# A transformer block pair on one core: separate chunk stages against items between the steps of attention

## The chip, the cores and the metric

One core of one Trainium2 chip. The metric is the device time of one execution in microseconds (us): the median of the runs, lower is better. TensorE (PE) multiplies into PSUM, VectorE (DVE), ScalarE (ACT) and GpSimd (POOL) compute on SBUF and PSUM, SyncE (SP) issues nearly all DMAs. Each engine takes its instructions in program order; waits are on semaphores.

## The reference

The input x has 4 batches of 1024 positions and 128 features. Four blocks add to it in turn:

```python
x = x + attn_a(layernorm(x), ...)   # 16 heads of 8, ALiBi bias, no mask
x = x + ffn(layernorm(x), ...)
x = x + attn_b(layernorm(x), ...)   # q, k, v through a 64-wide latent, rope on half of q and k, causal
x = x + ffn(layernorm(x), ...)      # the same weights again
```

`ffn` is a dense layer 128 to 512 with bias, a butterfly of nine stages, bias, exact gelu, another butterfly of nine stages, a dense layer 512 to 128 and two biases. Scores are scaled by 1/sqrt(8); `attn_a` adds -|i - j| / 2^head, `attn_b` masks j > i. Both end in a 128 x 128 projection.

## The kernel before

**Folding.** The butterflies are linear, so GpSimd multiplies them into the dense weights once (`butterflies`, L978; results WUP, WDNT, BEFF), and TensorE folds the latent weights of attn_b into WB (L1155). Both results are used behind attention 0 only.

**Phases.** The program is a row of stages, and after each of them all five engines meet in `end_phase` (L201): CA (normalize x, project q, k, v of layer 0), attention 0, CB (output projection, ffn, norm, projections of layer 1), attention 1, CC (output projection, ffn, output). A chunk is half a batch, 512 positions; there are eight of them.

**Chunk stages** (`Chunks`, L212). `slots` runs the chunks in a software pipeline of three: while `first` does output projection and statistics, `second` does the ffn and `third` the projections. q and k are split in two parts of float32r (SPL) and written to DRAM (`qs`, `ks`, L676), since attention wants them with heads on partitions. PSUM has eight banks, four for each parity of chunk.

**Attention** (`Attention`, L685). A unit is one batch and four heads, 16 units. A step is one block of 128 keys against 512 queries for four heads: 16 steps a unit in attention 0, 12 in attention 1 (causal). Per step TensorE does the scores of the next step (L778, diagonal blocks add a bias or mask with L760), ScalarE the exps (L865, two a step, out of two pairs of PSUM banks), TensorE the weighted sum (L801, bank 7). Softmax needs each row's maximum first: it is taken from a separate product of q and k (L818), 128 queries by up to 512 keys, one PSUM bank each, called a piece; VectorE reduces it (L903). A unit has 64 pieces in attention 0 and 48 in attention 1. The maxima are negated, split, transposed (`rows`) and written as extra rows into QA by SyncE (`maxima`, L950; DMA QA<-MT), one unit ahead. `plan` (L712) spreads the pieces of the next unit over the steps, some before the weighted sum and some behind it. Pieces, `rows` and `out` (transpose of the result, divide by the sum into O) use three side banks in turn (`side_bank`, MAX_SLOTS = 3): TensorE may be three items ahead of VectorE, in one order. An attention begins with the pieces of its first unit and LEAD = 20 more, with nothing beside them.

**Loads.** `load_unit` (L931) brings q and k of a unit from DRAM to 16 or 32 partitions, 1 MB in six DMAs and two small ones. Four units fit. SyncE issues the first two (EARLY) in `chunks_sp` (`between`, L657) before the stores of the last chunk, signals the phase in `attention_sp` (L962), waits for all stores (L964), and issues the other two. Later units are loaded four ahead.

## Time and profile before

| | us |
|---|---|
| median of 3 runs | 1795.57 |
| lowest, highest | 1794.9, 1801.07 |
| the profiled execution, timed | 1795.79 |
| its span (first to last instruction) | 1793.8 |
| mean granted TensorE clock, share of full | 0.92 |
| PE busy | 1575.4 (88%) |
| DVE busy | 1225.6 (68%) |
| ACT busy | 927.4 (52%) |
| POOL busy | 248.1 (14%) |

Busy time is the union of an engine's instructions; ends of matmuls are modelled, so a busy PE is not PE at its peak. PEld is the weight load of TensorE, which overlaps matmuls. In a timeline, brackets give the engine's idle time before a row and what ended it; "issue" is time with no wait that the profile shows. SPq is SyncE's queue, where a row's time is that of issuing, not of moving the data.

### The profile page before, as it was taken

What the parts mean: (1) busy time and instruction counts of PE and PEld (TensorE: products, weight loads), DVE (VectorE), ACT (ScalarE), POOL (GpSimd) and SP (SyncE); (2) the same over time, 40 slices, a digit from 0 to 9 for tenths busy, and PEclk for the clock granted to TensorE, in tenths of its full rate; (3) what the DMA queues carried; (4) which work ended last, traced back from release to release, by engine and by line L of the source; (5) the groups of instructions that cost most, each with busy time, mean ns of one, the idle gap of its engine ahead of it and who ended that gap; (6) DMA issues with size and microseconds to landing.
All of it is one profiled execution on the core that took longest, in us unless ns stands there. A gap on an engine that the chain in (4) does not pass through costs nothing.

```text
span 1793.8 us, 31214 instructions
## 1 busy us (share of the span) xinstructions
PE 1575.4 (88%) x12796; PEld 794.4 (44%) x12796; DVE 1225.6 (68%) x2573; ACT 927.4 (52%) x1136; POOL 248.1 (14%) x282
## 2 busy tenths in 40 slices
PE   3459699999999999999986894859999999999788
PEld 2234244444444444444423562525555555554366
DVE  3329488888888888888802773737777777777133
ACT  1300466666666666666673331035555655556543
POOL 2319983000000000000002441000000000000021
PEclk8655799999999999999997997569999999999999
DMA  8532131000000000000000112100100101000001
GB/s 154 224 102 87 61 97 49 25 22 23 22 23 23 23 24 25 25 26 2 2 2 1 55 64 105 67 21 30 41 33 36 41 29 41 34 27 2 2 18 30
DMA packets 32285, 77.03 MB, mean 43 GB/s; under 512 B 4768, under 2 KB 16304, under 8 KB 27616
## 3 DMA queue, kind: packets, MB, share of 16 engines
q1 hardware_dynamic: 29360, 65.08, 10.6%
q0 software_dynamic: 2784, 9.96, 1.8%
q8 instruction: 101, 1.65, 0.4%
q14 instruction: 40, 0.33, 0.1%
HBM read 55.10 MB, written 20.01 MB: 42 GB/s over the span
## 4 chain that ended last, share of the span: by engine, by line
PE 66%; DVE 14%; SPq 8%; ACT 5%; DMA 4%; issue 2%; POOL 1%; DVEq 0%; ACTq 0%; POOLq 0%
PE PS L801 20%; PE PS L818 18%; PE PS L778 10%; PE PS L760 8%; DVE MX L903 8%; ACT WORK L865 4%; PE PS L324 3%; DMA QA<-MT 3%; PE PS L832 2%; DVE WORK L591 2%; DMA ks<-SPL 1%; SPq L1050 1%; SPq L943 1%; SPq L676 1%; SPq L936 1%
## 5 line engine op out<-in xcount | busy, mean ns | idle before, releaser
L903 DVE TENSOR_REDUCE MX<-PS 128x1 f32<-128x512 f32 (+3 forms) x1792 | 1026.4, 627 | 298.4 <-PE PS L760 184.0
L865 ACT ACTIVATE WORK<-PS 128x1024 f32<-128x1024 f32 (+3 forms) x896 | 786.8, 931 | 510.3 <-PE PS L760 359.2
L818 PE MATMUL PS<-KA,QA 50*128 50x512 f32 (+3 forms) x1792 | 607.8, 478 | 31.1 <-SPq L962 22.2
L818 PEld LDWEIGHTS PS<-KA,QA 50*128 50x128 f32 x1792 | 277.4, 193 | 425.9 <-DVE MX L903 366.8
L801 PE MATMUL PS<-WORK,V 128*9 128x512 f32 (+3 forms) x3584 | 430.4, 552 | 1.0 <-ACT WORK L865 0.9
L778 PE MATMUL PS<-QA,KA 50*128 50x512 f32 (+3 forms) x1792 | 337.8, 417 | 67.0 <-DMA QA<-MT 41.9
L778 PEld LDWEIGHTS PS<-QA,KA 50*128 50x128 f32 x1792 | 169.2, 187 | 141.0 <-ACT WORK L865 80.9
L760 PE MATMUL PS<-MASK,HALVES 64*128 64x128 bf16 x2048 | 188.0, 226 | 0.0
L760 PE MATMUL PS<-DIST,HALVES 64*128 64x128 bf16 x2048 | 168.1, 225 | 0.0
L517 POOL TENSOR_TENSOR RS<-VE,HALF 128x4 f32<-128x4 f32 x32 | 32.5, 1017 | 726.9 <-DVE VE L584 726.9
L985 POOL TENSOR_TENSOR WORK<-WORK 128x256 f32<-128x256 f32 (+1 forms) x156 | 125.6, 833 | 18.1 <-DMA WORK<-in_up_w 8.6
L760 PEld LDWEIGHTS PS<-DIST,HALVES 64*128 64x128 bf16 x2048 | 80.4, 98 | 88.5 <-issue 66.9
L760 PEld LDWEIGHTS PS<-MASK,HALVES 64*128 64x128 bf16 x2048 | 94.0, 98 | 39.4 <-issue 18.9
L1082 POOL MEMSET MX<- 128x128 f32 x1 | 0.2, 205 | 662.1 <-DVEq L203 662.1
L433 ACT COPY WORK<-PS 128x512 f32<-128x512 f32 x48 | 28.0, 584 | 122.1 <-PE PS L309 122.1
L801 PEld LDWEIGHTS PS<-WORK,V 128*9 128x9 f32 x3584 | 53.2, 88 | 78.2 <-issue 45.6
L565 DVE TENSOR_TENSOR X<-PS,X 128x512 f32<-128x512 f32 x32 | 22.1, 690 | 92.4 <-PE PS L328 71.1
L591 DVE TENSOR_SCALAR WORK<-X,MV,RS 128x128 f32<-128x128 f32 x128 | 49.1, 446 | 46.3 <-POOL RS L517 46.3
L324 PE MATMUL PS<-WORK,WUP 128*128 128x512 f32 x128 | 70.0, 662 | 8.3 <-DVE WORK L607 6.3
L309 PE MATMUL PS<-ID,WORK 128*128 128x128 f32 x192 | 34.4, 308 | 43.0 <-DVE WORK L591 38.7
L919 DVE RECIPROCAL RD<-PS 128x16 f32<-128x16 f32 x64 | 15.9, 249 | 76.8 <-PE PS L832 76.8
L363 PE MATMUL PS<-WDN,WORK 128*128 128x128 f32 x512 | 61.5, 276 | 7.0 <-ACT WORK L441 7.0
(73 smaller groups left out, 721.3 us busy)
## 6 DMA issues: line engine op xcount, KB each, us to landing
QA<-qs SPq DMA_DIRECT2D x128, 128.0 KB
KA<-ks SPq DMA_DIRECT2D x64, 256.0 KB
qs<-SPL SPq DMA_DIRECT2D x16, 512.0 KB, 2.7
ks<-SPL SPq DMA_DIRECT2D x16, 512.0 KB, 2.8
WORK<-in_up_w POOLq DMA_DIRECT2D x9, 512.0 KB, 8.9
WORK<-in_down_w POOLq DMA_DIRECT2D x9, 512.0 KB, 4.3
X<-in_x SPq DMA_DIRECT2D x4, 512.0 KB, 7.2
QA<-MT SPq DMA_DIRECT2D x128, 8.0 KB, 1.8
```

Of the source, the lines that this page charges most:

```text
L309: mm = pe.transpose(bank(j, 0)[:, t * P:(t + 1) * P], src[:, t * P:(t + 1) * P], ID[:, :])
L324: pe.matmul(bank(j, 2 + n % 2), lhs, rhs, start=True, stop=True).then_inc(c.wide_full[j], 1)
L363: mm = pe.matmul(bank(j, 1)[:, t * P:(t + 1) * P], gel[j][:, n * CH + t * P:n * CH + (t + 1) * P], WDN[:, n, :], start=(n == 0), stop=(n = ...
L591: s = nc.vector.tensor_scalar(xn[j][:, t * P:(t + 1) * P], row_of(it, j, t), MV[:, j, t, 0:1], RS[:, j, t:t + 1], ALU.subtract, ALU.mult)
L760: return pe.matmul(to, HALVES[head_rows(e, HALF_ROWS), f, :], block[head_rows(e, HALF_ROWS), f, :], start=False, stop=f == 1)
L778: mm = pe.matmul(score_banks(n)[:, e, lo:CH], KA[rows, g, pair, kb * P:(kb + 1) * P], QA[rows, g, pair, qc * CH + lo:(qc + 1) * CH], start ...
L801: mm = pe.matmul(PS[32 * h:32 * h + VW, OT_BANK, lo:CH], V[:, b, kb, (g * HG + h) * VW:(g * HG + h + 1) * VW], PR[:, t % 2, 2 * pair + e, ...
L818: mm = pe.matmul(bank_[:, 0:width], QA[rows, g, pair, qt * P:(qt + 1) * P], KA[rows, g, pair, half * CH:half * CH + width], start=True, st ...
L832: mm = pe.transpose(bank_[:, t * P:(t + 1) * P], OT[:, i, t * P:(t + 1) * P], ID[:, :])
L865: nc.scalar.activation(PR[:, t % 2, 2 * pair:2 * pair + 2, lo:CH], score_banks(n)[:, :, lo:CH], ACT.Exp).then_inc(a.exp_done, 1)
L903: nc.vector.tensor_reduce(to, bank_[:, 0:width], AX_X, ALU.max).then_inc(a.side_free, 1)
L985: nc.gpsimd.tensor_tensor(dst, a, b, f).then_inc(bfly, 1)
```

## The change

Phases go, except one meeting (`begin`) behind the first stage and its loads. `Plan` replaces both `Attention` objects and CB and CC: one list of steps over both attentions (32 units, 448 steps), and for each step two lists of items, `early` (before the weighted sum) and `late` (behind it). The pieces of attention 1's first unit are spread over the last unit of attention 0. The work of a chunk becomes items, one side bank each at most, from step 3 of the unit that follows its batch; both chunks of a batch get the same steps, so each step's list holds the item of the first chunk and then that of the second. The last batch of layer 1 differs: its first chunk starts half-way through the last unit, its second behind the last step. The folding of the butterflies' results (`widen`) is an item of step 48. side_free becomes one semaphore for each of the three banks, released by VectorE or by ScalarE, whichever reads the item. Buffers of a chunk's work lie behind those of the exps, so ROT, BEFF, q32 and gel are placed anew; MX gets a second tile MXB for attention 1. SyncE's stores of the first stage come ahead of all loads, and the four first units are loaded before `begin`.

The core of the diff:

```diff
-        def end_phase(e, n):
-
-            e.drain().then_inc(phase, 1)
-            e.wait_ge(phase, ENGINES * n)
...
+        def begin(e):
+
+            e.drain().then_inc(begun, 1)
+            e.wait_ge(begun, ENGINES)
...
+        def begin_sp(sp):
+            c = Begin
+            for n in range(NC * B):
+                b, j = divmod(n, NC)
+                for qk in range(2):
+                    sp.wait_ge(c.parts_done[j], 2 * b + qk + 1)
+                    store(sp, 0, b, j, qk, c.stored[j])
...
+            def chunk(self, layer, b, j):
+
+                u = G * (B * layer + b) + G - 1
+                t = self.first[u + 1] + 3 if (layer, b) != (1, B - 1) or j else self.first[u] + self.half(u) + 3
+                c = (layer, b, j)
+                self.late[t] += [("attended", c)]
+                self.late[t + 1] += [("project_out", c)]
+                self.late[t + 3] += [("norm", c, 0)]
+                self.late[t + 4] += [("normed", c, 0)]
+                self.late[t + 5] += [("expand", c, n) for n in range(HC)]
+                self.late[t + 7] += [("contract", c)]
+                if layer == 1:
+                    self.late[t + 8] += [("output", c)]
+                    return
+                self.late[t + 9] += [("norm", c, 1)]
+                self.late[t + 10] += [("normed", c, 1)]
+                self.late[t + 12] += [("turn", c, 0, 0), ("turn", c, 0, 1)]
+                self.late[t + 14] += [("turn", c, 1, 0), ("turn", c, 1, 1)]
+                self.late[t + 15] += [("store", c, 0)]
+                self.late[t + 16] += [("values", c)]
+                self.late[t + 17] += [("store", c, 1)]
...
+                    elif kind == "expand":
+                        n = item[2]
+                        if n == 0:
+                            A.wait_used(pe, "normed", c, 0)
+                            A.wait_used(pe, "widen", 1)
+                        mm = pe.matmul(bank_, WUP[:, n * P:(n + 1) * P], Buffers.xt[j], start=True, stop=True)
+                    elif kind == "contract":
+                        for n in range(HC):
+                            A.wait_used(pe, "expand", c, n)
+                        for t in range(CT):
+                            for n in range(HC):
+                                mm = pe.matmul(bank_[:, t * P:(t + 1) * P],
+                                               Buffers.gel[j][:, n * CH + t * P:n * CH + (t + 1) * P],
+                                               WDN[:, n, :], start=(n == 0), stop=(n == HC - 1))
+                    elif kind == "turn":
+                        A.wait_used(pe, "normed", c, 1)
+                        mm = pe.matmul(bank_, WB[:, 2 * item[2] + item[3], :], Buffers.xt[j], start=True, stop=True)
+                    elif kind == "values":
+                        mm = tiles(bank_, Buffers.xt[j], WB[:, 4, :])
+                mm.then_inc(A.side_full, 1)
+
...
-            for t in range(total):
-                todo = a.side[t]
-                cut = (len(todo) + 1) // 2
-                if t + 1 < total:
+            for t in range(A.total):
+                if t + 1 < A.total:
                     scores(t + 1)
-                for x in todo[:cut]:
+                for x in A.early[t]:
                     side(*x)
                 weighted(t)
-                for x in todo[cut:]:
+                for x in A.late[t]:
                     side(*x)
-            for x in a.side[total]:
-                side(*x)
-
-
-        def attention_act(act, a):
-            ns = a.ns
-
+            for t in range(A.total, len(A.late) - 1):
+                for x in A.items(t):
+                    side(*x)
...
+                    elif kind == "expand":
+                        n = item[2]
+                        if n == 0 and (layer, b) != (0, 0):
+                            before = (0, b - 1, j) if layer == 0 else (0, B - 1, j)
+                            act.wait_ge(A.low_done, A.number["turn", before, 1, 1] + 1)
+                        s = nc.scalar.activation(Buffers.gel[j][:, n * CH:(n + 1) * CH], bank_, ACT.Gelu,
+                                                 bias=BUP[:, n:n + 1])
+                    else:
...
+                elif kind == "project_out":
+                    c = item[1]
+                    add(c, k, item, A.x_biased if c[0] == 0 else None, A.number.get(("attended", c)))
+                    A.wait_used(dve, *item)
+                    stats(*c[1:], A.number[item])
+                elif kind == "contract":
+                    c = item[1]
+                    add(c, k, item, A.ffn_biased, A.fed[c])
+                    if c[0] == 0:
+                        A.wait_used(dve, *item)
+                        stats(*c[1:], A.number[item])
+                else:
+                    c, qk, i = item[1:]
+                    j = c[2]
+                    cols = slice(j * CH, (j + 1) * CH)
+                    dst, table = ((Buffers.turned[j][qk], COS), (ROT[:, :], SIN))[i]
+                    n = A.number["turn", c, qk, 1]
+                    if i == 1 and n:
+                        dve.wait_ge(A.turned, n)
+                    nc.vector.scalar_tensor_tensor(out=dst, in0=bank_, scalar=SCALE if qk == 0 else 1.0,
+                                                   in1=table[:, cols], op0=ALU.mult, op1=ALU.mult).then_inc(free, 1)
+                    if i == 1:
+                        A.wait_used(dve, "turn", c, qk, 0)
+                        A.wait_used(dve, *item)
+                        nc.vector.tensor_tensor(Buffers.q32[j][qk], Buffers.turned[j][qk], ROT[:, :],
+                                                ALU.add).then_inc(A.turned, 1)
+                        dve.wait_ge(A.turned, n + 1)
+                        if c[1]:
+                            dve.wait_ge(A.stored[c[1] - 1], 64)
+                        else:
+                            dve.wait_ge(Begin.stored[j], 32 * B)
+                        nc.vector.tensor_copy(SPL[:, j, qk, 0, :], Buffers.q32[j][qk]).then_inc(A.high_done, 1)
+
...
-            sp.drain().then_inc(phase, 1)
-            for j in range(NC):
-                sp.wait_ge(before.stored[j], 32 * B + 1)
-            for u in range(EARLY, G):
-                load_unit(sp, a, u)
-            sp.wait_ge(phase, ENGINES * n)
...
+                if 0 <= t < A.total and t + 1 == A.first[A.at[t][0] + 1]:
+                    u = A.at[t][0]
+                    if u + G < len(A.units):
+                        sp.wait_ge(A.exp_done, 2 * (t + 1))
+                        layer, b, _ = A.units[u + G]
+                        if layer:
+                            sp.wait_ge(A.stored[b], 64)
+                        load_unit(sp, u + G)
+            sp.wait_ge(out_sem, 16 * NC * B)
...
-            chunks_sp(sp, CA, AA)
+            begin_sp(sp)
+            for j in range(NC):
+                sp.wait_ge(Begin.stored[j], 32 * B)
+            for u in range(G):
+                load_unit(sp, u)
             sp.wait_ge(setup, 16 * (2 * (2 * G + 1) + 14))
-            attention_sp(sp, AA, CA, 1)
-            end_phase(sp, 2)
-
-            chunks_sp(sp, CB, AB)
-            attention_sp(sp, AB, CB, 3)
-            end_phase(sp, 4)
-            chunks_sp(sp, CC)
+            begin(sp)
+            attention_sp(sp)
 
...
-            chunks_pe(pe, CA)
-            end_phase(pe, 1)
-
-
...
-            attention_pe(pe, AA)
-            end_phase(pe, 2)
-
-            for n in range(HC):
-                pe.transpose(PS[:, 0, n * P:(n + 1) * P], WDNT[:, n * P:(n + 1) * P], ID[:, :])
-            for n in range(HC):
-                mm = pe.matmul(PS[:, 1, n:n + 1], BEFF[0:1, n * P:(n + 1) * P], ID[0:1, 0:1], start=True, stop=True)
-            mm.then_inc(folded_pe, 1)
-            pe.wait_ge(fold_copied, 3)
-            chunks_pe(pe, CB)
-            end_phase(pe, 3)
-            attention_pe(pe, AB)
-            end_phase(pe, 4)
-            chunks_pe(pe, CC)
+            attention_pe(pe)
```

## Rows read from the trace of the kernel before

**Rows 1.** Stages: length, busy us of PE, PEld, DVE, ACT, POOL, clock, DMA.

```profile
0.00:113.00 113.00, 40.59 (x128) 24.05 (x128) 31.74 (x116) 25.89 (x42) 29.85 (x33) 0.71 0.61 165
113.00:192.80 79.80, 62.17 (x219) 35.14 (x219) 51.53 (x88) 0.76 (x2) 60.03 (x78) 0.50 0.31 99
192.80:948.00 755.20, 739.91 (x6115) 317.16 (x6116) 611.27 (x1062) 513.04 (x544) 82.85 (x107) 0.99 0.07 27
948.00:1080.00 132.00, 111.06 (x557) 71.13 (x558) 80.88 (x261) 43.69 (x71) 50.90 (x44) 0.92 0.12 44
1080.00:1184.60 104.60, 52.25 (x229) 33.51 (x228) 47.26 (x102) 2.41 (x4) 6.20 (x6) 0.59 0.21 77
1184.60:1697.00 512.40, 490.48 (x5103) 256.95 (x5103) 371.61 (x824) 305.78 (x418) 0.00 (x0) 0.99 0.07 28
1697.00:1793.80 96.80, 78.96 (x448) 56.47 (x448) 31.36 (x120) 35.84 (x57) 18.30 (x16) 0.93 0.08 22
```

**Rows 2.** Same view: one unit of each attention, one CB chunk, three CC chunks.

```profile
393.83:441.20 47.37, 46.89 (x391) 20.35 (x391) 41.49 (x72) 32.02 (x34) 0.00 (x0) 1.00 0.07 25
1400.00:1432.10 32.10, 31.21 (x330) 16.71 (x329) 25.23 (x57) 18.94 (x27) 0.00 (x0) 1.00 0.09 36
1024.00:1040.00 16.00, 14.42 (x78) 9.32 (x76) 11.60 (x37) 5.50 (x9) 7.12 (x7) 1.00 0.18 67
1731.00:1762.00 31.00, 27.98 (x170) 20.42 (x169) 11.91 (x46) 12.99 (x21) 6.87 (x6) 1.00 0.09 26
```

**Rows 3.** Timeline in attention 0 (start, us): VectorE's step; ScalarE's without maxima.

```profile
403.20 2.48 DVE L903 TENSOR_REDUCE MX<-PS 128x1 f32<-128x512 f32 x4 [0.33 <-PE PS L818]
903.86 1.94 ACT L865 ACTIVATE WORK<-PS 128x1024 f32<-128x1024 f32 x2 [0.72 <-PE PS L760]
```

**Rows 4.** Groups by line, three CB chunks, 1008 to 1056: busy us, mean ns.

```profile
L577 DVE BATCH_NORM_STATS2 STATS<-X 128x6 f32<-128x128 f32 x24 | 5.2, 281 | 0.9
L591 DVE TENSOR_SCALAR WORK<-X,MV,RS 128x128 f32<-128x128 f32 x24 | 9.5, 457 | 0.0
L565 DVE TENSOR_TENSOR X<-PS,X 128x512 f32<-128x512 f32 x7 | 4.8, 687 | 11.1 <-PE PS L328 11.1
```

**Rows 5.** Timeline of ScalarE at the first step of attention 1.

```profile
1186.18 1.28 ACT L865 ACT_TABLE_LOAD   x1 [85.03 <-PE PS L760]
1187.47 1.94 ACT L865 ACTIVATE WORK<-PS 128x1024 f32<-128x1024 f32 x2
```

**Rows 6.** Timeline of SyncE's issues before attention 0.

```profile
84.63 1.41 SPq L936 DMA_DIRECT2D QA<-qs  x2
89.98 1.23 SPq L936 DMA_DIRECT2D QA<-qs  x2
108.78 4.28 SPq L676 DMA_DIRECT2D ks<-SPL  x1
138.79 1.25 SPq L936 DMA_DIRECT2D QA<-qs  x2
168.42 2.48 SPq L956 DMA_DIRECT2D QA<-MT  x4
```

**Rows 7.** DMA issues on the page: number, KB each, median us to landing.

```profile
qs<-SPL SPq DMA_DIRECT2D x16, 512.0 KB, 2.7
```

**Rows 8.** Busy us, clock, DMA share, GB/s, in 92 to 108 us.

```profile
92.00:108.00 16.00, 0.00 (x0) 0.00 (x0) 1.21 (x5) 0.00 (x0) 0.73 (x1) 0.58 0.13 54
```

**Rows 9.** Timeline of the opening: last subtraction, fold, last maxima, scores, last butterfly.

```profile
91.47 1.26 POOL L529 TENSOR_TENSOR SPL<-WORK,SPL 128x512 fp32r<-128x512 f32 x1 [0.44 <-ACT SPL L455]
113.28 10.43 PE L1155 MATMUL PS<-BD,O 128*128 128x32 f32 x48 [21.73 <-SPq L962]
168.43 8.14 DVE L903 TENSOR_REDUCE MX<-PS 128x1 f32<-128x512 f32 x13
192.77 1.22 PE L778 MATMUL PS<-QA,KA 50*128 50x512 f32 x4 [16.93 <-DMA QA<-MT]
285.84 1.43 POOL L985 TENSOR_TENSOR WDNT<-WORK 128x256 f32<-128x256 f32 x2
```

More of the change, by code:

```diff
@@ L33 @@
 LATENCY = 900
-EARLY = 2
 SCORE_PAIRS = 2
@@ L326, in rows @@
-            def rows(it, j, src, weights, full):
-                for t in range(CT):
-                    mm = pe.matmul(bank(j, 1)[:, t * P:(t + 1) * P], src[:, t * P:(t + 1) * P], weights,
-                                   start=True, stop=True)
-                mm.then_inc(full[j], 1)
-            weights, VALUES = (WQKV, 2) if c.project == 0 else (WB, 4)
-            def do(part, step, *more):
-                if part:
-                    step(*part, *more)
-            def attended(it, j):
-                pe.wait_ge(c.o_copied[j], it + 1)
-                turn(it, j, 0, os_[j])
@@ new lines, in statistics @@
+        def statistics(dve, b, j, stats_done, mv_done, var_ready, n):
+            for t in range(CT):
+                s = nc.vector.bn_stats(STATS[:, j, t, :], row_of(b, j, t))
+            s.then_inc(stats_done, 1)
+            wait_apart(dve, stats_done, n + 1)
+            for t in range(CT):
+                s = nc.vector.bn_aggr(MV[:, j, t, :], STATS[:, j, t, :])
+            s.then_inc(mv_done, 1)
+            dve.wait_ge(mv_done, n + 1)
+            nc.vector.tensor_scalar(VE[:, j, :], MV[:, j, :, 1], EPS, None, ALU.add).then_inc(var_ready, 1)
@@ L742, in plan @@
                             items.append(("out", u - 1, 1))
-                        side[u * self.ns + s] = items
-                side[self.units * self.ns] = [("out", self.units - 1, 1)]
-                k = 0
-                self.side = {}
-                for t in range(-1, self.units * self.ns + 1):
-                    self.side[t] = []
-                    for item in side[t]:
-                        self.side[t].append((k, item))
-                        k += 1
-        AA, AB = Attention(0), Attention(1)
@@ L755, in attention_pe @@
-        def attention_pe(pe, a):
-            ns = a.ns
+                        cut = (len(items) + 1) // 2
+                        self.early[t], self.late[t] = items[:cut], items[cut:]
+                    at = end
+                self.late[self.total].append(("out", len(self.units) - 1, 1))
+            def chunk(self, layer, b, j):
[18 more added lines that the diff above has]
+                self.late[t + 17] += [("store", c, 1)]
@@ L869, in attention_act @@
             exps(0)
[L870 to L871 removed]
+            for t in range(A.total):
+                if t + 1 < A.total:
                     exps(t + 1)
[L873 to L879 removed]
@@ new lines, in side @@
+            def side(k, item):
+                kind = item[0]
+                if kind == "norm":
+                    c = item[1]
+                    n = A.number[item]
+                    dve.wait_ge(A.rstd_ready, n + 1)
+                    normalize(*c[1:], Buffers.xn[c[2]]).then_inc(A.xn_ready, 1)
+                    return
+                if kind not in ("piece", "rows", "out", "project_out", "contract", "turn") and item != ("widen", 1):
+                    return
+                A.wait_full(dve, k)
@@ L933, in load_unit @@
+        def load_unit(sp, u):
+            layer, b, g = A.units[u]
             for e in range(2):
```

1006 lines of the change are left out of this document (447 added, 559 removed).

## The prediction

> **What bounds the kernel now.** I read four views in this order. First the busy time by stage [rows 1], with the borders taken from the chain that ended last. Attention 0 (192.8 to 948.0 us) and attention 1 (1184.6 to 1697.0) take 1267.6 us of the span, and in both TensorE is busy 96 to 98% of the time at granted clock 0.99. The other 526 us are five stages with less: the beginning (0 to 113), the fold and the opening maxima (to 192.8, clock 0.50), the chunk stage CB (948 to 1080), the opening of attention 1 (1080 to 1184.6, TensorE busy half the time) and the last chunk stage CC (96.8 us). Second, one steady unit of each attention and one steady chunk of each chunk stage [rows 2]: TensorE is busy 46.89 of 47.37 us in a unit of attention 0, 31.21 of 32.1 in one of attention 1, and also 14.42 of 16.0 us in a chunk of CB and 27.98 of 31.0 in three chunks of CC. So TensorE is what ends last nearly everywhere; idle TensorE time is in the openings, at the ends of stages, and in 1.6 us per CB chunk. Third, the timeline inside a step: VectorE reduces four banks in 2.48 us of a step of 47.37 / 16 = 2.96 and ScalarE has 0.72 us idle in a 2.66 us step without maxima [rows 3]. VectorE is close behind TensorE: 41.49 us busy per unit leave it (47.37 - 41.49) / 16 = 0.37 us a step, and (32.1 - 25.2) / 12 = 0.57 in attention 1 [rows 2]. Fourth, the DMA queue of SyncE around 113 us, which matters below.
>
> **What goes.** From the last step of attention 0 to the first of attention 1: 132.0 + 104.6 = 236.6 us [rows 1]. CC: 96.8 us. Together 333.4.
>
> **What the moved work costs.** A pair of chunks becomes items behind the steps of the next batch. TensorE is full there, so its work is paid in full: a pair of layer 0 costs 2 x 14.42 = 28.8 us, a pair of layer 1 costs 27.98 x 2 / 3 = 18.7 [rows 2]. The opening maxima of attention 1 (68 pieces) go into the last unit of attention 0, as three pieces a step where it had hardly any; a step with four takes 2.96, one with none 2.66 [rows 3], so I take 1.5 us for the unit, 0 to 5 as bounds.
>
> **Stalls.** Only three side banks lie between TensorE and VectorE, and VectorE takes its items in order. An item that gives VectorE more than TensorE makes TensorE wait for a bank, less what is absorbed: one reduce of lead (0.62) and the slack of the step (0.37), together 1.0 us, or 1.2 in attention 1. For both chunks of a pair:
> - project_out: an add of 0.69 and bn_stats of 5.2 / 6 = 0.87 [rows 4], and about 0.55 for bn_aggr and EPS, an estimate from what the chunk's 11.6 us leave; so 4.2 us for two, against 2.0 of TensorE (estimate, eight 128-column matmuls a chunk at the pitch of the 14.42 us chunk). 4.2 - 2.0 - 1.0 = 1.2.
> - norm, twice: no bank, four tensor_scalars that took 9.5 / 6 = 1.58 a chunk, 3.2 for two [rows 4]; 3.2 - 1.0 = 2.2 each. The mean of 457 ns is that of a stage in which GpSimd worked beside them for 7.1 of 16 us [rows 2].
> - contract: the first chunk's statistics pass under the second's 3.7 us of matmuls; 0.3 remains.
> - turn: what a chunk leaves of VectorE's 11.6 us is 11.6 - 2 x (0.69 + 1.42 + 1.58) = 4.2, less than TensorE's eight wide matmuls. Nothing.
> - expand: ScalarE changes table to Gelu and back. The load itself takes 1.28 us and the exp stands right behind it [rows 5]. Going in, it hides under the first three expands but for 0.25; coming back, the last Gelu (0.69), load and two exps (2.04) take 4.0 us against 3.5 of TensorE work ahead of the next scores. 0.8.
>
> Sum 6.7 a pair in attention 0. Three pairs: 3 x (28.8 + 6.7) = 106.5. Pair (0, 3) runs in attention 1, with more slack: 28.8 + 6.0 = 34.8. Layer 1 has neither the second norm nor statistics behind contract: 1.0 + 2.0 + 0.8 = 3.8, three pairs 3 x (18.7 + 3.8) = 67.5. All stalls: 20.1 + 6.0 + 11.4 = 37.5 us. Bounds: 0, and twice this.
>
> The Trainium skill has a rule against this part: ScalarE: Activation LUTs, What ACT_TABLE_LOAD costs, puts a change of table set at 1283 ns and a drain of 1380 ns on top. The trace agrees with the first figure and shows no room for the second, since the activation starts 0.01 us behind the load. By the page seven pairs with two changes would cost another 7 x 2 x 1.38 = 19 us at most, an estimate, and the total would be 1761.
>
> **The end.** Behind the last step stand the second half of chunk (1, 3, 0) and all of (1, 3, 1). CC took 96.8 us for eight chunks at a pace of 10.33 [rows 1, 2], so one chunk's way through is 96.8 - 7 x 10.33 = 24.5. Ahead of it in TensorE's order are expand and contract of the other chunk, 9.3 - 2.3 = 7. Tail 31 (24 to 36). Its first half lies in the last unit: 1 us.
>
> **The beginning, which gets longer.** This is a move past a queue. Before, SyncE issues two units' loads, then the last two stores, signals the phase at 113.1, and issues the other two units at 138.8, when the stores have landed [rows 6]. After, the stores go first, SyncE waits for them, issues all four units and only then signals `begin`, for which all engines wait. The loads are slow: from 84.6 to 138.8 two units and two stores passed; the stores are 2.7 us each when alone [rows 7], so a unit takes (54.2 - 5.4) / 2 = 24.4 us. Between 92 and 108 the engines moved 54 GB/s at a DMA share of 0.13 [rows 8]: few of the 16 work on such a load. Issues run ahead of the data by what the queue holds: at 113.1 the last issue was done and at 138.8 the last data, 25.7 us. After: the last subtraction ends at 92.7 [rows 9], its store lands at 95.5, four units have landed at 95.5 + 97.6 = 193.1 and are all issued at 193.1 - 25.7 = 167. So `begin` passes at 167, not 113.3. From there the fold (10.4 us) and 84 maxima pieces to 176.6 took 63.3 us [rows 9]; the same again ends at 230. Before, TensorE then waited 16.2 us until 192.8 for QA<-MT, issued at 170.3 behind the loads; now the queue has emptied by 193 and that wait goes. Start of attention 0: 230 for 192.8, 37 us later. Bounds: from 117 + 63 = 180 (all four units issued at the 5.3 us pace of an empty queue, so that nothing is later) to 193 + 63 = 256 (`begin` waits for all the data). GpSimd's butterflies start at `begin` too: 287.3 - 113.3 = 174 us [rows 9] end at 341; their item `widen` stands at step 48, at 230 + 48 x 2.96 = 372. It costs nothing with 31 us to spare.
>
> **The sum**, against the span of the profiled execution, 1793.8: 229.8 + 755.2 + 1.5 + 106.5 + 512.4 + 34.8 + 67.5 + 1 + 31 = 1739.7. That execution was timed at 1795.79, 2.0 over its span and 0.2 over the median of the three runs. Forecast 1741.7, so **1742 us**, 3% faster. In words: 333.4 us go; 4 x 28.8 + 3 x 18.7 = 171.3 come back as TensorE work, 37.5 as stalls, 37 at the start, 31 as tail and 2.5 in the last units.
>
> **Rivals.**
> - *The gate does not slip.* If the queue takes four units without blocking, the start stays near 193: 1705. For it: the first unit was issued in 5.3 us. Against it: behind two units a store's issue took 4.28 us [rows 6]. 0.12.
> - *No stalls.* TensorE's three banks and its waits inside matmuls cover everything: 1742 - 37.5 = 1704. Against it: VectorE's slack is 0.37 us a step. 0.12.
> - *Stalls twice as large*, by handoffs that I did not count (each item's semaphores, norms held by GpSimd): 1742 + 37.5 = 1780. 0.12.
> - *Slower.* TensorE and VectorE run in lockstep through three banks, so that VectorE's added work does not pass under TensorE's but adds to it. It is 4 x 23.2 + 3 x 7.9 = 116.5 us [rows 2], 79 more than my 37.5: 1821. It decides (above 1804.5) once 100 of the 116.5 are exposed. Against it: expand and contract are half of TensorE's added time and need VectorE little. 0.05.
> - *widen is late* because butterflies slow down beside attention: they would have to take 31 us more; each further us costs one. 1742 to 1760. 0.04.
>
> The forecast's own case, 1715 to 1768, has 0.55.
>
> **How the numbers follow.** 0.5% is what a measurement here can tell from no change, so faster is under 1786.6 and slower over 1804.5. The forecast, the first two rivals and the last are faster, 0.83; of the third half, 0.06; so 0.88 or 0.89. Same: 0.06, from larger stalls together with the page's drain or the later gate. Slower: 0.06. The range reaches to the first two rivals below and to the doubled stalls above: 1700 to 1782, which leaves out some 0.2.
>
> **What would show it.** `begin` near 167 with TensorE idle from 90 to there and no wait for QA<-MT at the first scores; first exp at 230; units of attention 0 that host a pair longer by 35 us in sum; two ACT_TABLE_LOADs a pair; last output 31 us after the last step. The prediction is wrong if the drain of SyncE waits for data (start at 256), if hosted units grow by over 45 us a pair, or if TensorE's clock falls in the hosted steps: the pairs then cost twice.

## The result, and the profile after

| | before | after |
|---|---|---|
| median of 5 runs each, us | 1796.48 | 1783.29 |
| lowest, highest | 1794.9, 1801.07 | 1780.39, 1785.65 |
| the profiled execution: span | 1793.8 | 1778.6 |
| mean granted clock | 0.92 | 0.919 |

The ratio is 0.992, with a 95% interval of 0.99 to 0.9939: 13 us faster, where 54 were forecast. The sign was right; the time is 41 us over the forecast and 1.3 us above the range.

The first view is the stages of the kernel after, with the columns of [rows 1] (length; busy us of PE, PEld, DVE, ACT, POOL; clock; DMA share and GB/s). The borders are the fold, the first scores, and the last copy into OT of three units (the two units before the fourth border are the last of attention 0):

```profile
113.00:158.40 45.40, 0.00 (x0) 0.00 (x0) 0.00 (x0) 0.00 (x0) 0.00 (x0) 0.50 0.13 53
158.40:220.40 62.00, 61.52 (x214) 34.84 (x215) 50.20 (x86) 0.75 (x2) 42.71 (x55) 0.50 0.21 71
220.40:1019.20 798.80, 769.25 (x5983) 354.41 (x5984) 649.76 (x1224) 488.55 (x532) 145.77 (x168) 0.98 0.10 36
1019.20:1108.30 89.10, 88.59 (x786) 40.01 (x784) 66.03 (x129) 64.13 (x70) 0.00 (x0) 1.00 0.09 32
1108.30:1743.50 635.20, 607.91 (x5591) 330.47 (x5590) 423.38 (x997) 345.67 (x476) 26.51 (x23) 0.95 0.08 30
1743.50:1778.60 35.10, 22.30 (x104) 14.85 (x104) 6.27 (x22) 9.13 (x13) 3.60 (x4) 0.85 0.05 15
```

In the first 45.4 us shown no engine computes: all wait for `begin`, which stands behind SyncE's issue of four units' loads (TensorE is idle for 65.28 us there). In what follows TensorE is as full as forecast, but the granted clock is not 0.99 as in the attentions of [rows 1]: it is 0.98 and 0.95.

To see where the time went I took the start of each unit's last copy into OT as a mark; both kernels make 64 such copies in the same order. Four marks of the kernel after, from the timeline of ScalarE: the first unit's, the two around the units that host pair (0, 0), and the last unit's:

```profile
273.01 0.59 ACT L739 COPY OT<-PS 128x512 f32<-128x512 f32 x1
417.92 0.59 ACT L739 COPY OT<-PS 128x512 f32<-128x512 f32 x1
554.84 0.59 ACT L739 COPY OT<-PS 128x512 f32<-128x512 f32 x1
1743.51 0.59 ACT L739 COPY OT<-PS 128x512 f32<-128x512 f32 x1 [0.53 <-PE PS L586]
```

In the kernel before, the first of these is at 244.50, the last at 1694.26, and the two units between the second and the third took 95.28 us; here they take 136.92. Done for every stretch, the change of time against before is:

| stretch | forecast | measured |
|---|---|---|
| start, to the first unit's last copy | +37 | +28.5 |
| units 1 to 3 (`widen` from step 48) | 0 | +1.6 |
| pairs (0, 0), (0, 1), (0, 2) | 3 x 35.5 = 106.5 | 41.6 + 41.5 + 41.8 = 124.9 |
| last two units of attention 0 (68 pieces more) | 1.5 | 6.0 |
| stages between, gone | -236.6 | -243.2 |
| pair (0, 3) | 34.8 | 46.6 |
| pairs (1, 0), (1, 1), (1, 2) | 67.5 | 29.2 + 26.3 + 29.6 = 85.1 |
| last two units and tail | -64.8 | -0.3 - 64.4 = -64.7 |
| sum | -54.1 | -15.2 |

The measured column closes on the spans: 1778.6 - 1793.8 = -15.2. Of the 38.9 us between the columns, the seven pairs have 256.6 - 208.8 = 47.8; everything else together came out 8.9 better.

Now the pairs. The busy time by window, for the two units that hold (0, 0), (0, 3), (1, 0) and (1, 1):

```profile
417.92:554.84 136.92, 128.86 (x940) 62.11 (x938) 105.67 (x217) 76.64 (x87) 14.22 (x12) 0.96 0.09 33
1108.29:1219.15 110.86, 105.08 (x813) 58.71 (x811) 74.07 (x185) 50.48 (x71) 11.73 (x10) 0.89 0.12 42
1283.42:1376.92 93.50, 89.54 (x770) 49.97 (x770) 59.33 (x143) 48.24 (x68) 4.59 (x4) 0.91 0.08 30
1441.17:1531.79 90.62, 86.57 (x770) 48.79 (x770) 59.38 (x143) 48.13 (x67) 4.61 (x4) 0.94 0.09 32
```

Each has a clock well under 1.00, where the steady units of before had 1.00 [rows 2]. Added up from the trace, TensorE ran at 1.2 instead of 2.4 GHz for 10.2 us in each of the first three pairs, 23.9 in (0, 3), and 17.1, 10.2 and 17.1 in the last three: 98.9 us. I call such a stretch a fall of the clock, or time at half clock. In it TensorE does half its work, so about half of that, 49.4 us, is lost: the size of the 47.8. The Trainium skill (TensorE: Matmul & The Clock Gate, HAM oscillation) prices time at half clock in the same way, and experiment 2 below measures it.

What TensorE did before its clock fell shows in the start of pair (0, 0). Timeline of all engines, the rows of interest:

```profile
434.27 2.05 PE L594 MATMUL PS<-WOUT,WORK 128*128 128x128 f32 x16
435.53 0.68 DVE L772 TENSOR_TENSOR X<-PS,X 128x512 f32<-128x512 f32 x1
436.25 0.88 DVE L324 BATCH_NORM_STATS2 STATS<-X 128x6 f32<-128x128 f32 x4
...
437.76 0.69 DVE L772 TENSOR_TENSOR X<-PS,X 128x512 f32<-128x512 f32 x1
438.49 0.87 DVE L324 BATCH_NORM_STATS2 STATS<-X 128x6 f32<-128x128 f32 x4
...
439.92 0.17 DVE L331 TENSOR_SCALAR VE<-MV 128x4 f32<-128x4 f32 x1
440.00 3.69 DVE L793 TENSOR_REDUCE MX<-PS 128x1 f32<-128x512 f32 x6
...
440.74 0.50 PE L617 MATMUL PS<-KA,QA 50*128 50x512 f32 x1 [1.73 <-DVE MX L793]
...
442.89 1.82 PE L586 MATMUL PS<-WORK,V 128*9 128x512 f32 x8
...
446.35 1.04 PE L586 MATMUL PS<-WORK,V 128*9 128x512 f32 x8
446.39 3.08 DVE L335 TENSOR_SCALAR WORK<-X,MV,RS 128x128 f32<-128x128 f32 x8
...
450.12 0.49 PE L617 MATMUL PS<-KA,QA 50*128 50x512 f32 x1 [2.17 <-DVE MX L793]
```

Both projections stand in one step's list, so VectorE works on adds and statistics from 435.53 to 440.09 and reduces nothing; TensorE runs out of side banks and waits 1.73 us. Two steps on, eight tensor_scalars in a row (3.08 us) cost a wait of 2.17. These are stalls that I had forecast, 1.2 and 2.2, and about of that size. What I had not forecast is the row at 442.89: the same eight matmuls that take 1.04 us at 446.35 take 1.82. The windows of 4 us over the same place (clock third from the right):

```profile
436.00:440.00 4.00, 2.81 (x22) 1.03 (x21) 3.57 (x21) 1.94 (x2) 1.03 (x1) 1.00 0.07 29
440.00:444.00 4.00, 3.26 (x19) 1.42 (x19) 3.69 (x7) 1.94 (x2) 1.01 (x1) 0.64 0.02 6
444.00:448.00 4.00, 3.88 (x23) 1.26 (x19) 2.82 (x8) 2.47 (x3) 0.43 (x1) 0.94 0.00 0
448.00:452.00 4.00, 1.88 (x10) 1.41 (x11) 3.86 (x7) 0.64 (x2) 2.13 (x2) 0.92 0.00 0
452.00:456.00 4.00, 4.00 (x24) 1.44 (x23) 1.34 (x3) 3.38 (x4) 0.00 (x0) 0.66 0.00 0
```

Each of these two waits is followed by a fall: TensorE is busy 2.81 of 4 us and then clock 0.64, busy 1.88 and then 0.66. A third fall (0.57 in 468 to 472) follows 464 to 468, busy 2.91, where ScalarE comes back from Gelu to exp and TensorE waits for it twice in one step, 0.67 and 0.42 us. A wait of 0.91 us behind the second norm, at 489.64, has no fall behind it. All waits of the pair together: TensorE is idle for 136.92 - 128.86 = 8.1 us, 7.1 more than in the same two units of before, where I had forecast 6.7. In attention 1 one wait of 1.66 us at 1128.74 is followed by a longer stretch:

```profile
1126.00:1130.00 4.00, 2.09 (x16) 1.26 (x12) 3.79 (x14) 1.17 (x2) 1.97 (x2) 1.00 0.14 57
1130.00:1134.00 4.00, 4.00 (x18) 1.53 (x19) 2.23 (x5) 1.58 (x2) 0.00 (x0) 0.57 0.02 10
1134.00:1138.00 4.00, 4.00 (x29) 1.85 (x29) 3.96 (x12) 1.94 (x2) 1.77 (x2) 0.50 0.00 0
...
1150.00:1154.00 4.00, 4.00 (x10) 1.75 (x9) 0.00 (x0) 2.41 (x4) 0.00 (x0) 0.87 0.00 0
```

There TensorE was busy throughout by the record and stayed at half clock for some 20 us (1130 to 1150). Why the clock came back at once in one place and late in another stays open.

### The profile page after: what moved, and what is told of

It is laid out like the page before. It is cut to its first block, busy times and chain, and to the rows that moved or that the text cites. A ratio compares the mean times of both kernels' runs of the same rounds, so it can differ in the third digit from the quotient of the medians.

```text
span 1778.6 us, 31143 instructions
## 1 busy us (share of the span) xinstructions
PE 1587.6 (89%) x12796; PEld 797.3 (45%) x12796; DVE 1227.2 (69%) x2573; ACT 934.1 (53%) x1132; POOL 248.6 (14%) x282
## 4 chain that ended last, share of the span: by engine, by line
PE 71%; DVE 15%; SPq 6%; ACT 4%; issue 2%; DMA 1%; POOL 0%; POOLq 0%; DVEq 0%; ACTq 0%
PE PS L586 20%; PE PS L617 18%; PE PS L564 10%; DVE MX L793 8%; PE PS L547 8%; PE PS L600 4%; PE PS L659 3%; PE PS L665 3%; ACT WORK L700 3%; SPq L892 2%; DVE WORK L335 2%; SPq L1008 1%; DVE STATS L324 1%; SPq L885 1%; PE PS L670 1%
## 5 line engine op out<-in xcount | busy, mean ns | idle before, releaser
L793 DVE TENSOR_REDUCE MX<-PS 128x1 f32<-128x512 f32 x1024 | 643.3, 683 | 209.5 <-PE PS L547 147.4
L617 PE MATMUL PS<-KA,QA 50*128 50x512 f32 (+3 forms) x1792 | 602.7, 473 | 35.1 <-DVE MX L793 18.1
L793 DVE TENSOR_REDUCE MXB<-PS 128x1 f32<-128x512 f32 (+3 forms) x768 | 386.6, 551 | 168.4 <-PE PS L547 100.0
L617 PEld LDWEIGHTS PS<-KA,QA 50*128 50x128 f32 x1792 | 270.3, 193 | 451.6 <-issue 196.9
L586 PE MATMUL PS<-WORK,V 128*9 128x512 f32 (+3 forms) x3584 | 442.0, 566 | 0.1
L564 PE MATMUL PS<-QA,KA 50*128 50x512 f32 (+3 forms) x1792 | 350.2, 425 | 20.6 <-ACT WORK L700 20.1
L864 POOL TENSOR_TENSOR RS<-VE,HALF 128x4 f32<-128x4 f32 x24 | 24.3, 1014 | 1190.9 <-DVE VE L331 1190.9
L547 PEld LDWEIGHTS PS<-DIST,HALVES 64*128 64x128 bf16 x2048 | 83.1, 98 | 86.9 <-issue 63.2
L547 PEld LDWEIGHTS PS<-MASK,HALVES 64*128 64x128 bf16 x2048 | 91.1, 98 | 41.6 <-issue 20.8
L1081 PE MATMUL PS<-BD,O 128*128 128x32 f32 (+1 forms) x48 | 10.4, 392 | 65.3 <-SPq L211 65.3
L659 PE MATMUL PS<-WORK,WUP 128*128 128x512 f32 x128 | 62.6, 644 | 0.7 <-issue 0.7
L665 PE MATMUL PS<-WDN,WORK 128*128 128x128 f32 x512 | 61.2, 282 | 1.7 <-ACT WORK L722 1.7
L665 PEld LDWEIGHTS PS<-WDN,WORK 128*128 128x128 f32 x512 | 60.2, 198 | 4.4 <-issue 3.3
L722 ACT ACTIVATE WORK<-PS,BUP 128x512 f32<-128x512 f32 x64 | 44.0, 687 | 25.0 <-PE PS L659 25.0
```

The lines of the kernel that those rows point to most:

```text
L547: return pe.matmul(to, HALVES[head_rows(e, HALF_ROWS), f, :], block[head_rows(e, HALF_ROWS), f, :], start=False, stop=f == 1)
L564: mm = pe.matmul(score_banks(n)[:, e, lo:CH], KA[rows, g, pair, kb * P:(kb + 1) * P], QA[rows, g, pair, qc * CH + lo:(qc + 1) * CH], start ...
L586: mm = pe.matmul(PS[32 * h:32 * h + VW, OT_BANK, lo:CH], V[:, b, kb, (g * HG + h) * VW:(g * HG + h + 1) * VW], PR[:, t % 2, 2 * pair + e, ...
L617: mm = pe.matmul(bank_[:, 0:width], QA[rows, g, pair, qt * P:(qt + 1) * P], KA[rows, g, pair, half * CH:half * CH + width], start=True, st ...
L659: mm = pe.matmul(bank_, WUP[:, n * P:(n + 1) * P], Buffers.xt[j], start=True, stop=True)
L665: mm = pe.matmul(bank_[:, t * P:(t + 1) * P], Buffers.gel[j][:, n * CH + t * P:n * CH + (t + 1) * P], WDN[:, n, :], start=(n == 0), stop=( ...
```

## The experiments

All start from the kernel after and change one thing unless said otherwise. Theory A: two chunks in the same step make VectorE's items meet, TensorE waits, and the clock falls; the falls are the missing 48 us. Theory B: the stalls themselves are larger than thought, clock or not (the expectations say: by the handoffs between items, of which the stagger leaves as many). Theory C: what costs is ScalarE's change of table. "Pairs" are the seven extra times in the order (0, 0), (0, 1), (0, 2) | (0, 3) | (1, 0), (1, 1), (1, 2), with the us at half clock in brackets. The kernel before ran beside each group of runs, at medians of 1796.36, 1796.71 and 1796.03.

**1. The second chunk's items one step later.**

```diff
+STAGGER = 1
...
+                if (layer, b) != (1, B - 1):
+                    t += j * STAGGER
```

> The second chunk of each pair takes its items one step after the first (the last batch of layer 1 as before). In the changed kernel a pair costs 41.6 us in attention 0, 46.6 for pair (0, 3) and 26.3 to 29.5 in layer 1. Theory A: TensorE waits behind two adds and statistics (and two norms) in one step, and that wait also brings its granted clock down to half for 3.4 us three times a pair, 10 to 24 us in attention 1. Spread over two steps the waits nearly go and the clock stays at 1.00: pairs of 33 to 35, 34 to 36 and 21 to 23 us, total about 1730. Theory B: the excess over TensorE's work is the handoffs of the items, of which there are as many as before, and the clock falls are only a sign: 10 us less at most, 1773, since one stall of 1.2 us goes with each pair of norms or statistics. Theory C: the table loads cost it; there are twice as many now, so no faster than the changed kernel, 1783 or more.

Measured: 1726.43 (1723.48 to 1728.19), ratio 0.9597 [0.9566, 0.9628]: 57 us faster than after, by one step (53.6 between the profiled executions, of which the pairs have 51.9). Pairs 35.1 (0), 35.1 (0), 35.3 (0) | 37.1 (3.4) | 20.6 (0), 20.6 (0), 20.9 (0); the forecast had 35.5, 34.8 and 22.5. The windows over pairs (0, 0), (0, 3) and (1, 0), and then the 4 us windows over the place of the first two falls:

```profile
417.40:547.80 130.40, 126.04 (x940) 59.94 (x938) 104.53 (x217) 78.67 (x90) 14.17 (x12) 1.00 0.09 34
1088.40:1189.90 101.50, 97.03 (x813) 54.32 (x811) 73.08 (x185) 52.80 (x74) 12.92 (x11) 0.98 0.13 46
1254.10:1339.00 84.90, 82.51 (x770) 46.77 (x770) 58.22 (x143) 50.53 (x70) 4.56 (x4) 1.00 0.09 34
```

```profile
436.00:440.00 4.00, 3.71 (x26) 1.86 (x20) 3.72 (x11) 1.56 (x3) 2.28 (x2) 1.00 0.05 20
440.00:444.00 4.00, 3.29 (x26) 1.34 (x28) 3.81 (x14) 2.61 (x4) 1.02 (x1) 1.00 0.01 2
444.00:448.00 4.00, 3.80 (x28) 1.78 (x24) 4.00 (x11) 2.58 (x5) 1.27 (x1) 1.00 0.00 0
448.00:452.00 4.00, 4.00 (x20) 1.65 (x17) 2.83 (x6) 3.66 (x5) 1.28 (x1) 1.00 0.00 0
```

VectorE's busy time in the pair is that of after (104.53 for 105.67), so no work has gone, and the handoffs are as many; TensorE's longest wait in the whole of pair (0, 0) is 0.86 us, it is idle for 4.4 us in sum, and the clock stays at 1.00. Pair (0, 3), with the one fall, has the one longer wait, 1.20 us up to 1138.65.

One fall of this run stands outside the pairs, and shows that the meeting of two chunks isn't the only source. In units 1 to 3, which the edit doesn't touch, one small VectorE operation beside GpSimd's butterflies took 3.51 us where the 32 of its form, with this one, take 0.29 in the mean; TensorE waited 3.40 us for a bank, and 3.4 us at half clock followed from 309.06:

```profile
304.62 3.51 DVE L764 TENSOR_TENSOR MP<-NM,MP 128x32 fp32r<-128x32 f32 x1
...
308.79 0.58 PE L620 MATMUL PS<-KA,QA 50*128 50x512 f32 x1 [3.40 <-DVE MX L796]
```

These units came out 6.3 us longer than before, for 1.6 in the kernel after.

Theory C falls on the groups of the two kernels, because the staggered one loads tables twice as often and is the faster. After:

```profile
L722 ACT ACT_TABLE_LOAD x8 | 10.3, 1283 | 0.1
L700 ACT ACT_TABLE_LOAD x7 | 9.0, 1283 | 0.1
```

Staggered by one step:

```profile
L725 ACT ACT_TABLE_LOAD x15 | 19.2, 1283 | 0.3
L703 ACT ACT_TABLE_LOAD x14 | 18.0, 1283 | 0.2
```

The drain that the Trainium skill (ScalarE: Activation LUTs, What ACT_TABLE_LOAD costs) puts on top, 1380 ns, isn't seen either. Of the 29 loads in the staggered kernel's attentions 22 begin 0.02 us behind the activation ahead of them and have the next one 0.01 us behind their end. With 14 more loads six of the seven pairs came out at or under the forecast, which had no drain.

**2. Three steps, and two.** STAGGER = 3, and STAGGER = 2.

> As the stagger of one step, but by three steps, so that norm of the first chunk meets attended of the second, contract meets normed, and so on. Theory A: like the stagger of one, 1725 to 1735, a little more if items with much VectorE work still meet (second norm of one and contract of the other). Theory B: about 1773.

> The stagger by two steps and the start of the changed kernel. Now the second chunk's project_out meets the first's norm, and its contract the first's second norm. Theory A: VectorE's work of a step is again 3.7 us over TensorE's in two steps of a pair, so waits and falls come back there: pairs of 36 to 39 us in attention 0, total 1735 to 1755. Theory B (any stagger is as good): as with one step, 1726.

Three steps: 1757.14 (1752.85 to 1763.6), ratio 0.9774 [0.974, 0.9808]; pairs 36.7 (0), 38.2 (3.4), 39.9 (6.8) | 41.3 (6.8) | 24.8 (3.4), 24.8 (3.4), 28.3 (10.2). The expectation of 1725 to 1735 missed. The list of a chunk says why: with three steps the second norm of the second chunk (9 + 3) meets the first `turn` items of the first chunk (at 12). In pair (0, 0) VectorE does these two one behind the other from 495.32 to 499.98 and TensorE waits 1.90 us, its longest wait there; more distance isn't less meeting. That wait of 1.90 us stands at the same place in pairs (0, 0), (0, 1) and (0, 2), and only in the third does a fall follow. Two steps, a single run: 1745.7, pairs 37.7 (6.8), 36.3 (3.4), 34.9 (0) | 40.9 (10.2) | 26.1 (6.8), 24.5 (3.4), 26.3 (6.8), in the expected range. The run with three gives a clean price for a fall, since its first three pairs are the same code with no, one and two falls of 3.4 us:

```profile
422.40:554.40 132.00, 125.59 (x940) 59.30 (x938) 105.58 (x217) 78.66 (x89) 14.21 (x12) 1.00 0.09 34
649.70:783.20 133.50, 127.10 (x940) 60.03 (x938) 105.67 (x217) 78.66 (x89) 14.17 (x12) 0.99 0.09 34
878.60:1013.70 135.10, 128.74 (x940) 60.36 (x938) 105.77 (x217) 78.66 (x90) 14.17 (x12) 0.97 0.09 35
```

VectorE and ScalarE do the same work in each, and TensorE is idle for 6.4 us in each; the pair takes 132.0, 133.5 and 135.1. A fall costs 1.5 or 1.6 us, about half of its 3.4.

**3. Only the statistics made light.** This kernel leaves out three of the four bn_stats and bn_aggr of each chunk in the hosted steps, so its output isn't the reference's; items and steps stay.

```diff
-                statistics(dve, b, j, A.stats_done, A.mv_done, A.var_ready, n)
+                nc.vector.bn_stats(STATS[:, j, 0, :], row_of(b, j, 0)).then_inc(A.stats_done, 1)
...
+                nc.vector.bn_aggr(MV[:, j, 0, :], STATS[:, j, 0, :]).then_inc(A.mv_done, 1)
```

> Leaves out three of four bn_stats and bn_aggr in the statistics of each chunk hosted in an attention (mean and variance of the other tiles are old values); all else is the changed kernel. VectorE has 1.0 us less to do at each statistics. Theory A (VectorE's added work makes TensorE wait, and the wait brings the clock down): 2 us less stall at each project_out and 0 to 2 at contract of layer 0, and one clock fall less a pair, 1.7 us in attention 0 and 5 to 8 in attention 1: 1745 to 1755. Theory B (handoffs): only the 2 us of VectorE work at seven pairs, clock falls as before: 1768.

Measured: 1754.81 (1753.07 to 1760.15), ratio 0.9763 [0.9734, 0.9792], inside theory A's 1745 to 1755 and under B's 1768. Pairs 37.9 (6.8), 41.0 (13.7), 38.1 (6.8) | 41.8 (13.7) | 26.5 (10.2), 25.3 (6.8), 23.8 (3.4). In pair (0, 0) the wait behind the projections is gone but for 0.44 us, and the wait behind the norms is still 2.17 us, with 6.8 us at half clock behind it. So 28 us, half of the gain of experiment 1, came from the statistics alone; the other half needed the norms apart too.

**4. Only the second projection one step later.** Of the second chunk's items, project_out alone.

```diff
-                self.late[t + 1] += [("project_out", c)]
+                later = j if (layer, b) != (1, B - 1) else 0
+                self.late[t + 1 + later] += [("project_out", c)]
```

> Of the stagger only one item: the second chunk's project_out with its statistics comes one step later; norm, expand, contract and the rest stay together. Theory A (each meeting of VectorE-heavy items makes its own wait and its own fall of the clock): the fall behind project_out goes, those behind norm and behind the return from Gelu stay: a pair of attention 0 costs 41.6 - 1.7 - 1.2 = 38.7; in attention 1, where the long fall begins behind project_out, 5 to 9 us less a pair. Total 1783 - 3 x 2.9 - 4 x 7 = 1746. Rival: the fall comes from the amount of items in a unit, not from this meeting, then no more than 1.2 a pair goes: 1775.

Measured: 1771.23 (1762.33 to 1779.88), ratio 0.9855 [0.9818, 0.9891]; the profiled execution was the lowest, with pairs 39.5 (6.8), 43.1 (13.7), 40.0 (6.8) | 37.7 (0) | 26.6, 26.9, 26.8 (6.8 each). Layer 1 and (0, 3) did lose falls. The interval is 1764 to 1777 us: A's forecast of one wait less, one fall less, missed, and the rival's 1775 lies inside. In the trace, pair (0, 0) has no wait over 0.7 us behind the projections any more; the one behind the norms is still 2.17 us, and has 6.8 us at half clock beside it where after had 3.4, while in pair (0, 3) a wait of 2.11 has none. The rival, that the falls come from the amount of items in a unit, is out by experiment 1, where the same 940 matmuls and the same VectorE work stood in the same units without a fall. What is left is that the number of falls isn't one for each wait, and why stays open.

**5. More VectorE work in the staggered kernel.** Experiment 1 with twelve extra bn_stats, 2.6 us of VectorE, at each second projection, into a tile that nothing reads.

```diff
+                    if c[2] == 1:
+                        for m in range(3):
+                            for i in range(CT):
+                                nc.vector.bn_stats(SPARE[:, m, i, :], row_of(c[1], c[2], i))
```

> The stagger of one step, with twelve more bn_stats (2.6 us) on VectorE at each second project_out, into a spare tile; all else as there. It puts a wait back without any other item. Theory A: where the clock falls, a pair grows by more than the 2.6 us of VectorE, by half of the time at half clock: 35.1 to about 39 with one fall of 3.4 us; where it stays, by 2.6 at most. Rival (the clock is a sign only): each pair grows by 2.6 or less, whether the clock falls or not.

A single run: 1769.83, 43 us above experiment 1 for 7 x 2.6 = 18 us of work on an engine with slack. Pairs 38.5 (6.8), 39.5 (6.8), 38.1 (3.4) | 44.4 (17.1) | 28.4 (13.7), 30.1 (17.1), 27.0 (10.2). The three pairs of layer 1, which grew by 7.8, 9.5 and 6.1 us:

```profile
1270.10:1362.80 92.70, 88.16 (x770) 49.21 (x770) 60.66 (x155) 50.51 (x70) 4.56 (x4) 0.93 0.08 31
1427.00:1521.40 94.40, 89.82 (x770) 49.88 (x770) 60.70 (x155) 50.52 (x69) 4.56 (x4) 0.91 0.08 31
1585.70:1676.90 91.20, 86.73 (x770) 48.32 (x770) 60.61 (x155) 50.43 (x69) 4.57 (x4) 0.94 0.05 19
```

The staggered kernel had 58.22 us of VectorE here and 82.51 of TensorE at 1.00. VectorE grew by 2.4; TensorE's busy time by 5.6, 7.3 and 4.2, with the same 770 matmuls. A stall alone can't do that. Its idle time grew by 2.2, 2.2 and 2.1, and that part is what B would have. Half of the half-clock time is 6.8, 8.6 and 5.1; less that, these pairs are 21.5, 21.5 and 21.9, against 20.6, 20.6 and 20.9. This takes off a little too much, since TensorE is idle for part of its time at half clock. So the longer wait (2.92 us in pair (0, 0), and 2.9 in (1, 0)) costs 1 to 2 us by itself and the clock does the rest. B falls as the sole cause.

**6. The start: `begin` ahead of the loads.** SyncE passes `begin` and then loads all four units.

```diff
-            for u in range(G):
-                load_unit(sp, u)
             sp.wait_ge(setup, 16 * (2 * (2 * G + 1) + 14))
             begin(sp)
+            for u in range(G):
+                load_unit(sp, u)
```

> SyncE signals begin ahead of the four units' loads instead of behind them. In the changed kernel begin passes at 158 us and the first exp comes at 222.5. If the issue of the loads holds the start: begin at 97, fold to 108, maxima of unit 0 when it has landed (about 121), of unit 1 when that has (145), maxima done near 172; QA<-MT is then issued behind the last unit's issues (158) and lands behind their data at 185 to 193. First exp near 190, total 30 to 36 us less: 1747 to 1753. Rival: the loads themselves are what is waited for (all four, through queue order), the first exp stays after 215 and the total over 1775.

Measured: 1771.16 (1766.73 to 1775.36), ratio 0.9849 [0.9816, 0.9881], some 20 us over the expectation. Where the start lost its gain shows in two rows of TensorE and one of SyncE:

```profile
125.20 0.80 PE L617 MATMUL PS<-KA,QA 50*128 50x512 f32 x2 [19.65 <-DMA QA<-no_max]
...
173.73 3.89 SPq L905 DMA_DIRECT2D QA<-MT  x4
...
202.30 1.22 PE L564 MATMUL PS<-QA,KA 50*128 50x512 f32 x4 [24.63 <-DMA QA<-MT]
```

The opening maxima start at 125.20, but what they yield (QA<-MT) stands behind the loads of all four units in SyncE's queue, and TensorE waits 24.63 us for it: the wait of [rows 9], 16.93 us there, which after had lost, is back and larger. The first unit's last copy is at 255.4, 17.6 earlier. The pairs took 12.5 us back (43.2, 42.1, 45.3 | 47.8 | 30.5, 29.3, 30.9, with 17 to 27 us at half clock each): with items that meet, the number of falls isn't fixed by the code.

**7. Both.** Experiment 1, `begin` ahead of the loads of units 0 and 1, and the loads of units 2 and 3 behind the first QA<-MT.

> The stagger of one step, and begin ahead of all loads, with units 0 and 1 loaded then and units 2 and 3 only behind the first maxima's DMAs (QA<-MT). With begin ahead of all four loads the scores still waited 25 us for QA<-MT, queued behind the data of units 2 and 3. If that queue is the reason: maxima from 122 (unit 0 landed) to 174, QA<-MT lands at once, first exp near 177 against 222.5, 45 us less than the stagger alone: 1726 - 45 = 1681. Rival: QA<-MT is slow for another reason (its own small packets beside GpSimd's loads): first exp near 200, 1704.

Measured: **1683.77** (1677.95 to 1686.34), ratio 0.9369 [0.9347, 0.9391], 99.5 us under after and as expected. First unit's last copy at 224.9, 48.1 us earlier than after and 19.6 earlier than before. Pairs 35.2 (0), 35.5 (3.4), 35.5 (0) | 35.6 (0) | 20.6, 20.6, 20.9 (0). Its windows over the opening pieces and over all steps:

```profile
125.00:174.30 49.30, 49.08 (x166) 24.20 (x165) 48.47 (x83) 0.05 (x1) 46.60 (x61) 0.50 0.20 66
174.30:1641.00 1466.70, 1427.09 (x12321) 701.70 (x12319) 1129.74 (x2346) 912.95 (x1087) 149.09 (x161) 1.00 0.10 35
```

For 1466.7 us TensorE is 97% busy at clock 1.00. This is the version to keep.

**8. The early start without the stagger.** 

> The same order of SyncE without the stagger: the changed kernel with the start alone mended. 1783 - 45 = 1738, and the pairs as in the changed kernel (41.6 us in attention 0 with three falls of the clock).

A single run: 1745.46; the start gains its 44.7 us (copy at 228.3), the pairs again take some back: 43.2 (20.5), 41.7 (13.7), 40.6 (10.2) | 46.4 (20.5) | 33.7 (27.3), 29.4 (17.1), 30.9 (20.5), 265.9 us for 256.6. The stagger alone gave 56.9 us and this edit 37.8, together 94.7; both in one kernel gave 99.5. A part of that is seen: without the stagger the early start has 9.3 us more in its pairs than after, and the 3.40 us wait of experiment 1 in units 1 to 3 doesn't occur with both. With one run here the difference of 4.8 us isn't shown to be more than the spread.

**9. A shorter tail.** Experiment 7 with the last batch rearranged: all items of its second chunk three steps earlier in the plan, and those of its first chunk from the norm on one step earlier.

> On top of the stagger and the early begin: in the last batch of layer 1 the first chunk's norm, expand and contract come one step earlier, and the second chunk's attended stands directly behind the last out, ahead of the first chunk's contract in TensorE's order. The tail behind the last copy of OT is 33.9 us; contract (3.8) and the expands with the table load (about 5) stood ahead of the second chunk's chain in it. If these are on the path: 7 to 9 us less, 1684 - 8 = 1676. If the chain of the second chunk alone sets it: no change, 1684.

Measured: 1681.58 (1679.27 to 1685.97), ratio 0.9361 [0.9339, 0.9383], against 0.9369 [0.9347, 0.9391]: no difference. The tail fell by 2.1 us to 31.7 and the last two units grew by 2.5: what was moved ahead of the last copy took its time with it.

## Why the prediction was wrong, point by point

- **The step that failed** is the first one of "what the moved work costs": "TensorE is full there, so its work is paid in full", at the 14.42 and 27.98 us of [rows 2], which were measured at clock 1.00. The stalls and the clock were treated as separate questions, the clock only as a thing that would make the prediction wrong, with no chance and no price. But the stalls that I had counted one by one (1.2 behind the projections and 2.2 behind a norm; in pair (0, 0) 1.73 + 0.19, 2.17 for the first norm and 0.91 for the second) are what the clock falls on. The term that I put at nothing, without a reason, is the clock in the hosted steps; it is half of 98.9 us, 49.4. Experiments 1 and 5 show it from both sides: the stalls shortened, no falls, and pairs at 35.1 and 20.6; one stall lengthened by 2.6 us of work, and layer-1 pairs 6 to 10 us longer.
- **The stalls** were sized right in their sum, 6.7 for 7.1 in pair (0, 0), not each: the second norm took 0.91 for 2.2, and the projections and the way back from Gelu (0.67 + 0.42 for 0.8) more than forecast. Less half of the half-clock time the pairs of after are 36.5, 36.4 and 36.7, then 34.6, then 20.7, 21.2 and 21.1, against 35.5, 34.8 and 22.5. The split between work and stalls was less good than their sum: in experiment 1, at clock 1.00, TensorE's busy time grows by 126.04 - 94.33 = 31.7 us over the same two units of before, not 28.8, and its idle time by 3.4. The rival "stalls twice as large" gave nearly the measured time (1780) by another mechanism, and so is not confirmed by it.
- **The text's own bound** for a fall, "the pairs then cost twice", was far too dear: a fall of 3.4 us costs 1.6, and a pair had three to seven falls' worth.
- **The start**: 28.5 for 37. `begin` passed at 158.45, not 167, and the first exp started at 222.54, not 230. The mechanism held: SyncE issued the four units from 96.98 to 158.14, no data was waited for by its drain, and the wait for QA<-MT went. Four units went in 61.2 us of issuing, where I had 71.5 (95.5 to 167). By the packets of SyncE's queue the data of these loads ended at 187.6, not 193.1, and 29.5 us behind the last issue, where I had taken 25.7 from [rows 6]. The rival in which `begin` doesn't slip at all is out.
- **The last unit of attention 0**: 6.0 for 1.5. Before, TensorE was busy 76.4 of the 83.1 us; after, 88.59 of 89.1. The pieces brought 12.2 us of TensorE work, and there were 6.7 us of idle time to take it, of which 0.5 remain. I had priced them by the length of steps [rows 3] and not by TensorE's work.
- **What goes**: 243.2 for 236.6. The first unit of attention 1 took 38.0 us before, for 32.15 later, and its first 9 us, to 1193.6, had clock 0.50; behind the last unit of attention 0, which runs at 1.00, it has no such start. I had cut the windows at the first step and missed this.
- **Tail, widen**: -64.7 for -64.8 together with the last units, and +1.6 for 0. Both right.
- **Slower by lockstep** and **no stalls** are out: at full clock the stalls are there, and small.

## What to carry to other kernels

Where TensorE sets the time, a wait of one or two us can have a second price, the clock behind it; so look at the granted clock over windows of a few us wherever items are hosted, and put half the time at half clock into the sum as a term of its own, before calling a stretch "full". Two equal chains that share an engine should be offset by one step, and the offset tried, because a larger one can make other items meet. And of a load ahead of a meeting of all engines, ask which of it the first work needs.

## What was not expected of the hardware

- TensorE's clock fell to 1.2 GHz for 3.4 us behind single waits of 1.73 and 2.17 us inside stretches that were otherwise full, and once behind two of 0.67 and 0.42 in one step; with one of 0.86 (experiment 1, pair (0, 0)) it stayed at 2.4 GHz.
- Counted over the traces of the eleven changed kernels, from the first unit's last copy to the last unit's: 51 of 57 waits of 1.5 us or more had a fall from their start to 4 us behind their end, 4 of 8 of 1.1 to 1.5 us, and 12 of 38 of 0.8 to 1.1. And 11 of the 89 falls had no wait as long as 0.6 us ahead of them within that time. These are counts of this kernel's waits, not a rule.
- In attention 1 a stretch at half clock lasted some 20 us (1130 to 1150) with TensorE busy in every window.
- The same code gave no, one and two falls in three pairs of one execution (experiment 2), and an edit of the start alone changed the falls in pairs hundreds of us later (experiments 6 and 8); a wait of 1.20 us in pair (0, 3) had a fall beside it in experiment 1 and none in 7 and 9. Whether a wait near this size brings a fall depends on more than the wait.
- A `begin` that drains SyncE did not wait for the data of the loads issued ahead of it: the last issue ended at 158.14 and `begin` passed at 158.45, and its queue went on moving their data until 187.6.
